# Expert attention: another order of key and query tiles, the expert mix on GpSimd, the gate bias inside a weight matrix, and a tail matmul cut in portions

### What does this kernel compute?

```python
sx = jnp.einsum('bsh,ndh->bnsd', x, hl_w) + hl_b[None, :, None, :]
...
scores = jnp.einsum('bnesd,bntd->bnest', q, k) * d ** 0.5 + causal
att = jax.nn.softmax(scores, axis=-1)
qkv = jnp.einsum('bnest,bntd->bnesd', att, v)
...
gs = jax.nn.softmax(jnp.einsum('bnsf,nef->bnse', out, gate_w) + gate_b[None, :, None, :], axis=-1)
mixed = jnp.einsum('bnsed,bnse->bnsd', out.reshape(b, nh, s, ne, d), gs)
resid = sx[jnp.arange(nh), jnp.arange(nh)]
hn = layernorm(mixed + resid, ln_g, ln_b)
...
hx = jnp.where(pm, 0.0, fx @ fc1_w.T + fc1_b)
hx = jax.nn.relu(hx)
hx = jnp.where(pm, 0.0, hx @ fc2_w.T + fc2_b)
hx = layernorm(hx + fx, fnorm_g, fnorm_b)
```

### Which lines change?

The two step tables are put in another order. The expert bias of the gate becomes part of the gate weights (it stands in the row of the sum of probabilities, which is divided out later), so VectorE's addition of it goes. The sum over four experts, one VectorE reduction, becomes two GpSimd additions. In the tail, the masking of the hidden layer is done in halves at tiles 8 and 10 of head 2, and the eight second-layer matmuls in portions of 4, 2 and 2 at tiles 12, 13 and 14.

```diff
-KEY_STEPS = [(0, 0), (0, 3), (0, 1), (0, 2), (1, 0), (1, 7), (1, 1), (1, 6), (1, 2), (1, 5), (1, 3), (1, 4)]
-QUERY_STEPS = [(3, 0), (0, 0), (7, 0), (1, 0), (4, 0), (2, 0), (5, 0), (4, 1), (6, 0), (5, 1), (7, 1), (6, 1)]
+KEY_STEPS = [(0, 0), (0, 3), (0, 2), (0, 1), (1, 0), (1, 5), (1, 6), (1, 3), (1, 2), (1, 7), (1, 1), (1, 4)]
+QUERY_STEPS = [(0, 0), (4, 0), (1, 0), (3, 0), (2, 0), (7, 0), (5, 1), (5, 0), (6, 1), (6, 0), (4, 1), (7, 1)]
...
-               (2, 3): ("fxT", 0), (2, 7): ("f1", 0), (2, 9): ("f1", 1), (2, 13): ("f2", 0), (2, 15): ("q", 2),
+               (2, 3): ("fxT", 0), (2, 7): ("f1", 0), (2, 8): ("f1", 1), (2, 12): ("f2", 0), (2, 13): ("f2", 1),
+               (2, 14): ("f2", 2), (2, 16): ("q", 2),
...
-GATE_AT = (12, 13, 14, 15, 18, 19)
+GATE_AT = (12, 13, 14, 18, 19)
...
+HIDDEN_AT = ((2, 8), (2, 10))
+F2_TILES = ((0, 1, 2, 3), (4, 5), (6, 7))
...
                 elif kind == "f2":
-                    wait(pe, "f1_live", b + 1)
-                    for t in range(NT):
+                    wait(pe, "f1_live", 2 * b + (1 if j == 0 else 2))
+                    for t in F2_TILES[j]:
...
                 elif k == 1:
                     wait(dve, "g_sum", g + 1)
-                    bias = tw.fw("gate_b", lo=NE * n, n=NE).unsqueeze(1).to_broadcast([P, NT, NE])
-                    nc.vector.tensor_tensor(lg[:, 0], lg[:, 0], bias, ALU.add).then_inc(s["g_bias"], 1)
...
-            def gate_mix(g, n, b):
-
-                wait(dve, "g_w", g + 1)
-                if n == 0:
-                    wait(dve, "n_cent", 2 * b - 1)
-                nc.vector.reduce_sum(mix[:, :, n, :], weighed[:, :, :, :].rearrange("p t e f -> p t f e"),
-                                     axis=AX_X).then_inc(s["g_mix"], 1)
...
-            def live_hidden(b):
-                wait(dve, "f1_sb", 2 * b + 2)
-                nc.vector.scalar_tensor_tensor(hx[0:64, :], fT[:, :], 0.0, hx[0:64, :], ALU.not_equal,
+            def live_hidden(b, j):
+                wait(dve, "f1_sb", 2 * b + j + 1)
+                part = hx[0:64, 512 * j:512 * j + 512]
+                nc.vector.scalar_tensor_tensor(part, fT[:, 512 * j:512 * j + 512], 0.0, part, ALU.not_equal,
                                                ALU.mult).then_inc(s["f1_live"], 1)
...
+            def gate_pairs(g):
+
+                wait(pool, "g_w", g + 1)
+                nc.gpsimd.tensor_tensor(weighed[:, :, 0:2, :], weighed[:, :, 0:2, :], weighed[:, :, 2:4, :], ALU.add
+                                        ).then_inc(s["g_two"], 1)
+
+            def gate_mix(g, n, b):
+
+                wait(pool, "g_two", g + 1)
+                if n == 0:
+                    wait(pool, "n_cent", 2 * b - 1)
+                nc.gpsimd.tensor_tensor(mix[:, :, n, :], weighed[:, :, 0, :], weighed[:, :, 1, :], ALU.add
+                                        ).then_inc(s["g_mix"], 1)
...
+                            elif p == 21:
+                                gate_pairs(g - 1)
+                            elif p == 22:
+                                gate_mix(g - 1, (n - 1) % NH, b)
...
+            put("gate", np.asarray(x["L1_ffn_gate_b"][n, e]).reshape(1, 1), lo=84 * n + 68 + NE * e, row=DH)
```

More of the change, by code:

```diff
@@ L48 @@
 F_WEIGHTS, F_COLS = columns(
-    [("gate", 128, NH * 84), ("gate_b", 128, NH * NE),
+    [("gate", 128, NH * 84),
      ("ln_g", 128, D), ("ln_b", 128, D), ("fc1", 64, 128), ("fc1_b", 64, 1), ("fc2", 65, 64),
@@ L1496, in causal_heads @@
              "q_in0 q_in1 k_in0 k_in1 live0 live1 m_in0 m_in1 k_one k_zero q_zero stored consts_v "
-             "g_inv g_mul g_sum g_bias g_max g_sub g_exp g_z g_rz g_cf g_cfz g_w g_mix g_res "
+             "g_inv g_mul g_sum g_max g_sub g_exp g_z g_rz g_cf g_cfz g_w g_two g_mix g_res "
              "n_sum n_mean n_cent n_sq n_var n_eps n_root n_out n_g n_b f1_live y_add "
@@ L1534, in read @@
             wait(engine, "f1_sb", 2 * (b - 1) + j + 1)
-        elif kind == "f2":
+        elif kind == "f2" and j == 2:
             wait(engine, "y_sb", b)
@@ L1712, in tail @@
                 elif kind == "f2":
-                    wait(pe, "f1_live", b + 1)
-                    for t in range(NT):
+                    wait(pe, "f1_live", 2 * b + (1 if j == 0 else 2))
+                    for t in F2_TILES[j]:
                         last = nc.tensor.matmul(ps_m[:, D * t:D * t + D], hx[:, P * t:P * t + P], tw.fw("fc2"),
                                                 start=True, stop=True)
-                    last.then_inc(s["f2_mm"], 1)
+                    if j == 2:
+                        last.then_inc(s["f2_mm"], 1)
                 elif kind == "foT":
@@ L1825, in _ @@
             values(g, NH - 1, NSTEP - 1)
-            for item in [("r", 1), ("fxT", 0), ("f1", 0), ("f1", 1), ("f2", 0), ("foT", 0), ("fg", 0), ("fg", 1), ("fg", 2)]:
+            for item in [("r", 1), ("fxT", 0), ("f1", 0), ("f1", 1), ("f2", 0), ("f2", 1), ("f2", 2), ("foT", 0), ("fg", 0), ("fg", 1), ("fg", 2)]:
                 read(pe, *prev)
@@ L2017, in gate_step @@
                     wait(dve, "g_sum", g + 1)
-                    bias = tw.fw("gate_b", lo=NE * n, n=NE).unsqueeze(1).to_broadcast([P, NT, NE])
-                    nc.vector.tensor_tensor(lg[:, 0], lg[:, 0], bias, ALU.add).then_inc(s["g_bias"], 1)
+                    nc.vector.reduce_max(gz[:, 0, :], lg[:, 0], axis=AX_X).then_inc(s["g_max"], 1)
                 elif k == 2:
-                    wait(dve, "g_bias", g + 1)
-                    nc.vector.reduce_max(gz[:, 0, :], lg[:, 0], axis=AX_X).then_inc(s["g_max"], 1)
-                elif k == 3:
                     wait(dve, "g_max", g + 1)
@@ L2026, in gate_step @@
                                             ).then_inc(s["g_sub"], 1)
-                elif k == 4:
+                elif k == 3:
                     wait(dve, "g_exp", g + 1)
@@ L2136, in body @@
                                 gate_step(g - 1, (n - 1) % NH, GATE_AT.index(p))
-                            elif p == 22:
-                                gate_mix(g - 1, (n - 1) % NH, b)
                         if n == 0 and not last:
@@ L2148, in body @@
                                 norm_step(mixed, 2 * (b - 1), MIXED_AT.index((n, p)))
-                            elif (n, p) == (2, 11):
-                                live_hidden(b - 1)
+                            elif (n, p) in HIDDEN_AT:
+                                live_hidden(b - 1, HIDDEN_AT.index((n, p)))
                             elif (n, p) in OUT_AT:
@@ L2168, in _ @@
                 gate_step(g, NH - 1, k)
-            gate_mix(g, NH - 1, b)
             wait(dve, "g_res", NH * B)
@@ L2172, in _ @@
                 norm_step(mixed, 2 * b, k)
-            live_hidden(b)
+            live_hidden(b, 0)
+            live_hidden(b, 1)
             live_out(b)
@@ L2368, in _ @@
             gate_weights(g, NH - 1)
+            gate_pairs(g)
+            gate_mix(g, NH - 1, B - 1)
             gate_residual(g, NH - 1)
@@ L2473, in pack @@
             put(name, np.broadcast_to(np.asarray(x["L1_ffn_" + w]), (P, DH)), lo=DH * n)
-    put("gate_b", np.broadcast_to(np.asarray(x["L1_ffn_gate_b"]).reshape(NH * NE), (P, NH * NE)))
     return packed
```

### Where does the old version spend its time?

One profiled execution on the slowest core, in us unless ns is written; L12 is line 12 of the kernel. 1 busy time (PEld: TensorE's weight loads), 2 busy tenths in 40 slices (PEclk: granted clock), 3 DMA queues, 4 the chain that ended last, 5 costly groups with the idle time before them and its releaser, 6 DMA issues.

```text
span 3968.2 us, 65994 instructions
## 1 busy us (share of the span) xinstructions
PE 3508.8 (88%) x25468; PEld 1892.0 (48%) x25468; DVE 2600.4 (66%) x4041; ACT 2000.5 (50%) x2844; POOL 1285.1 (32%) x1924
## 2 busy tenths in 40 slices
PE   8877788885999997599999999999999999999994
PEld 5367444433555554344444444444444444444442
DVE  0156355544555443588888888888888888888882
ACT  0033344441333332266666666666666666666662
POOL 0023211101111111224444544445444454444545
PEclk9955699995999997699999999999999999999996
DMA  6300000000000000222212221222221222222210
GB/s 246 136 0 0 1 0 0 0 0 0 1 0 0 0 0 8 41 41 42 42 34 41 44 44 35 38 44 41 44 39 35 42 44 41 39 39 41 42 31 6
DMA packets 64239, 131.28 MB, mean 33 GB/s; under 512 B 38233, under 2 KB 38361, under 8 KB 61913
## 3 DMA queue, kind: packets, MB, share of 16 engines
q1 hardware_dynamic: 63979, 127.73, 14.8%
HBM read 38.48 MB, written 4.19 MB: 11 GB/s over the span
## 4 chain that ended last, share of the span: by engine, by line
PE 37%; DVE 12%; ACT 6%; issue 4%; POOL 1%; SPq 0%; DMA 0%; POOLq 0%; DVEq 0%
PE exp_ps_o L1662 11%; PE exp_ring L1646 9%; DVE exp_neg_max L1956 7%; PE exp_ring L1623 6%; ACT exp_probs L1840 5%; PE exp_ps_m L1693 3%; PE exp_ring L1635 2%; PE exp_ps_m L1749 1%; PE exp_ps_m L1715 1%; PE exp_ps_m L1677 1%; DVE exp_oT L1981 1%; PE exp_ps_m L1710 1%; DVE exp_q_lo L1993 1%; ACT exp_fT L1875 1%; PE exp_ps_m L1725 1%
## 5 line engine op out<-in xcount | busy, mean ns | idle before, releaser
L1956 DVE TENSOR_REDUCE exp_neg_max<-exp_ring 128x2 f32<-128x1024 f32 (+3 forms) x1536 | 1448.8, 953 | 299.4 <-PE exp_ring L1635 194.5
L1840 ACT ACTIVATE exp_probs<-exp_ring 128x1024 f32<-128x1024 f32 (+3 forms) x1536 | 1226.2, 809 | 663.2 <-PE exp_ring L1646 654.6
L2193 POOL TENSOR_SCALAR_AFFINE_SELECT exp_probs<-exp_probs 128x256 f32<-128x256 f32 x1024 | 417.7, 409 | 1217.3 <-ACT exp_probs L1840 1212.3
L1646 PE MATMUL exp_ring<-exp_q,exp_k 64*128 64x512 f32 (+3 forms) x3072 | 717.7, 444 | 50.0 <-DVE exp_neg_max L1956 43.2
L1623 PE MATMUL exp_ring<-exp_k,exp_q 63*128 63x512 f32 (+3 forms) x3072 | 605.0, 379 | 98.8 <-ACT exp_probs L1840 74.1
L1662 PE MATMUL exp_ps_o<-exp_probs,exp_v 128*32 128x512 f32 (+3 forms) x6144 | 667.0, 506 | 3.8 <-POOL exp_probs L2193 3.0
L1646 PEld LDWEIGHTS exp_ring<-exp_q,exp_k 64*128 64x128 f32 x3072 | 305.9, 185 | 637.9 <-DVE exp_neg_max L1956 308.1
L1623 PEld LDWEIGHTS exp_ring<-exp_k,exp_q 63*128 63x128 f32 x3072 | 307.2, 189 | 201.7 <-ACT exp_probs L1840 126.2
L1635 PE MATMUL exp_ring<-exp_masks 64*128 64x128 bf16 x4096 | 309.1, 224 | 0.0
L1198 DVE TENSOR_REDUCE att_neg_max<-att_ps_s 128x1 f32<-128x1024 f32 x128 | 156.4, 1222 | 139.1 <-PE att_ps_s L1036 138.2
L1060 PE MATMUL att_ps_o<-att_probs,att_v 128*65 128x512 f32 x512 | 237.8, 592 | 0.0
(11 more groups left out here) (302 smaller groups left out, 5027.9 us busy)
## 6 DMA issues: line engine op xcount, KB each, us to landing
tok_x<-x SPq DMA_DIRECT2D x16, 2176.0 KB, 8.4
exp_q<-exp_q_hi SPq DMA_DIRECT2D x512, 64.0 KB, 2.4
exp_k<-exp_k_hi SPq DMA_DIRECT2D x128, 128.0 KB, 2.4
exp_q<-exp_q_lo SPq DMA_DIRECT2D x256, 64.0 KB, 2.3
exp_k<-exp_k_lo SPq DMA_DIRECT2D x128, 64.0 KB, 2.4
exp_live<-exp_sees SPq DMA_DIRECT2D x256, 32.0 KB, 2.0
exp_q<-exp_m_rows SPq DMA_DIRECT2D x256, 4.0 KB
out<-exp_o SPq DMA_DIRECT2D x16, 256.0 KB, 2.7
```

The source lines that it names most:

```text
L1646: last = nc.tensor.matmul(slot[:, e, 0:w], k_in[n][64 * e:64 * e + 64, P * kb:P * kb + P], q_in[n][j][64 * e:64 * e + 64, q0:q0 + w], star ...
L1840: nc.scalar.activation(probs[:, step % 3, 2 * j:2 * j + 2, 0:w], ring[(2 * p) % 3][:, :, 0:w], ACT.Exp, scale=float(DH) ** 0.5).then_inc(s ...
L1956: nc.vector.tensor_reduce(neg_max[:, c, 2 * j:2 * j + 2, qb], ring[(2 * p + 1) % 3][:, :, 0:w], axis=AX_X, op=ALU.max, negate=True).then_i ...
L2193: nc.gpsimd.affine_select(block, block, pattern=[[0, 2], [1, P]], base=0, channel_multiplier=-1, compare_op=ALU.is_ge, fill=zero).then_inc ...
```

### How long did it take before?

| what | before |
|---|---|
| median of three runs | 3977.55 us |
| the profiled execution, its own time | 3969.85 us |
| its span in the trace | 3968.2 us |
| PE (TensorE matmul) busy | 3508.8 us, 88% |
| DVE (VectorE) busy | 2600.4 us, 66% |
| ACT (ScalarE) busy | 2000.5 us, 50% |
| POOL (GpSimd) busy | 1285.1 us, 32% |
| chain that ended last, share of the span | PE 37%, DVE 12%, ACT 6%, issue 4% |

### What was expected?

The prediction took the changed stage to be bound by TensorE, with VectorE close behind. From 3977 us it took 38 us for VectorE's relief and 8 us for the tail, giving 3931 us, stated as 3932 us, range 3875 to 3985 us.

### Did it help?

Change in run time: +1.4%.

The changed kernel took 4030.78 us (median of four runs, 4024.06 to 4031.54), the kernel before 3975.78 us beside it: a ratio of 1.0142, with a 95% interval from 1.0111 to 1.0173. It is slower by about 55 us.

A forecast was written before the change was run, and what follows sets the result against it.

The forecast's parts named there:

- The tail ... should give back half a microsecond an image.: Tail of each image: the mask and eight matmuls spread over more tiles were to save half a microsecond an image, 8 us.
- I let half of VectorE's 1.2 us reach the end: Mix and bias taken from VectorE at every head: 0.6 us times 64 heads was to be saved, 38 us.
- has the room: GpSimd, with 68 us to spare in a 132 us window, was to absorb two additions, an estimated 1.1 us.
- I book no net gain or loss: New order of steps in every head, the least certain term: more even TensorE load against costly odd steps, counted as zero.
- the other side: Odd steps: VectorE's maxima and output products outlast TensorE's work, a microsecond a head, 64 us, giving 3995 us; slower: chance 0.17.

### Why was the prediction wrong?

I forecast 3932 us; it was 4030.78 us, beside 3975.78 us for the kernel before. The changed stage works through 16 images of four heads, each head in 12 steps of two tiles. To keep TensorE's clock apart, I count an image at full clock: the sum of the medians of its four heads, over those that ran wholly at 2.4 GHz. That image takes 140.20 us before and 143.84 us after, 3.64 us more or some 58 us in all.

The main cause of the measured loss is in the tail, and it was counted as a gain: the change put two pairs of products that share one PSUM bank on neighbouring tiles. The head that holds the tail is 3.07 us longer, more than any other. With that tail alone in the kernel before, the time rose by 0.78% (0.61% to 0.95%) and an image at full clock by 2.47 us; with the tail still in portions but the distances put back, an image of the changed kernel fell by 2.59 us, 41 of the 58 us that it had lost at full clock. The new order of the steps is the second cause, 1.52 us an image or 24 us when it is done alone. The two overlap a little, since their sum is 3.99 us beside 3.64 us of the whole.

This ranking is one at full clock. By whole times the order weighs more, because with it the clock falls: the order alone made the kernel before 1.64% slower, with 225 us at half clock where the changed kernel has 82. Taken out of the changed kernel, the order brought its loss from 1.42% to 0.87%, the distances only to 1.27%.

Step by step:

- "The tail ... should give back half a microsecond an image." This step failed worst: the term stood at minus 8 us and came out at plus 40 (2.47 us an image, 16 times). It counted the length of the masking and of the matmuls, and not the bank they pass through. The second half of the first layer came one tile behind the first half (tiles 7 and 8), and the gate rows one tile behind a query projection (16 and 17); in each case TensorE has to wait until the readers have emptied the bank. Done one at a time in the kernel before, the first shift costs 1.06 us an image at full clock and the second 1.19 us.
- "I let half of VectorE's 1.2 us reach the end", 38 us for the mix and the bias that VectorE lost. With the old order nothing of it did: two kernels that differ in the mix and the bias alone agree within 0.03 us an image. In a second head TensorE was busy for 2.90 of 2.90 us in the step where the mix stood; in a fourth it idled 0.69 us there with the mix and as long without it. With the new order some of it may have come: the order alone takes 141.72 us an image, the changed kernel with its tail spaced 141.25 us. That is 8 us in all, and no run parts it from the portions of the tail. A sum of waits over a window doesn't say at which tile they fall, and here I put a share of the work in place of the wait at that tile.
- GpSimd "has the room": right for its own time. Its two additions took 0.73 and 0.46 us, 1.19 in sum, where I had an estimate of 1.1 us. But a VectorE subtraction grew beside GpSimd's operations, from 11.6 to 43.2 us in sum, so VectorE was relieved by 50.7 us and not by 77.
- "I book no net gain or loss" for the order: wrong by 24 us at full clock. The mechanism that I gave for the other side, wide maxima beside little TensorE work at the odd steps, is borne out in part. In a fourth head TensorE's idle time rose at the odd steps from 1.52 to 2.73 us and fell at the even ones from 1.36 to 0.90 us; its waits grew by 0.5 us for VectorE's maxima and by 0.5 us for ScalarE's exponentials, and no run took a maximum away. The cost is 1.52 us an image and not a microsecond a head. The query order alone costs 1.93 us an image. The order also helps where a head carries many projections: the second head is 0.65 us shorter in the changed kernel.
- TensorE's clock was no term of the prediction. In the changed kernel it stood at half for 82 us, 61 us before. The heads that this touched took some 25 us more than their medians, and some 23 us before, so the clock accounts for some 2 us of the difference. With the 58 us that makes 60; the first and the last image and the parts before and after the stage lost some 6 us less than 16 equal images would have, which leaves the 54 us between the two profiled spans.

The clock matters more for what could be mended. With the tail spaced the changed kernel still took 4026.81 us (ratio 1.0127, 1.0104 to 1.015), with 188 us at half clock and 1.05 us an image still lost at full clock. So the distances in the tail explain most of the loss at full clock, and putting them right does not by itself return it. The four kernels with the new key order, and those only, fell to half clock around the image's beginning; a wide query at the first step didn't stop it, a narrow one in the kernel before didn't bring it there. The new key order alone was not run. Why the clock falls there, and why at five of the fourteen images with the slower tail and at eleven with the spaced one, no run here shows.

### What carries over to other kernels?

When small products share one buffer, the distance between two users is part of the schedule: moving one item by one tile cost here 1.06 or 1.19 us an image, while 1.2 us a head taken from VectorE brought nothing with the old order. Work taken from an engine pays only at the tiles where another engine waits for it, so look at the busy time in that very step; where TensorE was full, the gain was zero. And judge an order of tiles at one clock, then look apart at where the clock fell: the new order alone was better at full clock than the new tail alone (141.72 and 142.67 us an image) and yet slower (1.64% and 0.78% over the kernel before).

### What did the runs show of the hardware that was not expected?

TensorE's clock fell from 2.4 to 1.2 GHz while the profile shows it busy for 5.00 of the 5.00 us before (the changed kernel with its tail spaced, at the end of an image); the longest idle gap in the 18 us ahead of that fall was 0.72 us. The same code at the same place kept full clock in other images: in the changed kernel six images began with such a fall and the others did not. In 56 matmuls of those 5.00 us, 16 were small products of the tail and the maxima and 40 belonged to the tiles of the attention.

A small VectorE subtraction (128x32 elements, 0.18 us in the kernel before at all 64 heads) took longer in the changed kernel, by the view of its line (shortest, median and longest in ns):

```profile
L2025 DVE TENSOR_TENSOR exp_lg<-exp_lg,exp_gz x64: 181/727/1065, 1707.3 to 3961.3; 128x32 f32<-128x32 f32 x64
```

In 42 of the 64 heads it was long, and each of these ended within 0.05 us of the end of a GpSimd operation of two tensors that was running. One of them in the timeline:

```profile
2526.85 2.05 POOL L343 TENSOR_TENSOR exp_xn<-exp_xc,exp_stat 128x512 f32<-128x512 f32 x2
...
2527.89 1.05 DVE L2025 TENSOR_TENSOR exp_lg<-exp_lg,exp_gz 128x32 f32<-128x32 f32 x1
```

GpSimd's pair ends at 2528.90 us, the subtraction at 2528.94 us. The Trainium skill says in SBUF — State Buffer, section SBUF: two separate sides, that a VectorE operation with two inputs in SBUF and a GpSimd operation that reads SBUF share a port pair, which the one that starts first holds to its end while the other stands; the trace agrees, with 1.05 us where 0.18 us would do. In the changed kernel with the order put back, and in the kernel before with the order alone or the tail alone, the median stayed at 0.18 us.
